# Criss-cross attention on one core: column energies that read k in place with a stride, and GpSimd copies of q alone

## The chip, the cores and the metric

The kernel runs on 1 core of one Trainium2 chip. The metric is device time in microseconds (us); lower is better. Engines are named as the profile names them: PE is TensorE's matmul, PEld its weight load, DVE VectorE, ACT ScalarE, POOL GpSimd, SP the engine that issues most DMAs. An engine's name with a q (SPq, ACTq) is its queue.

## The reference, cut to what matters

For each of 8 images of 512 channels and 96 x 96 pixels, q and k (64 channels each) and v (512 channels) are projected from x. Each pixel then attends to its own row and its own column, with one softmax over both:

```python
N, C, H, W = (8, 512, 96, 96); CQK = C // 8
q = jnp.einsum('nchw,oc->nohw', x, wq) + bq[None, :, None, None]
k = jnp.einsum('nchw,oc->nohw', x, wk) + bk[None, :, None, None]
v = jnp.einsum('nchw,oc->nohw', x, wv) + bv[None, :, None, None]
e_row = jnp.einsum('ncyx,ncyi->niyx', q, k)
e_col = jnp.einsum('ncyx,ncix->niyx', q, k)
e_col = jnp.where(diag, NEG, e_col)            # diag: the pixel itself
attn = jax.nn.softmax(jnp.concatenate([e_row, e_col], axis=1), axis=1)
a_row, a_col = (attn[:, :w], attn[:, w:])
out = jnp.einsum('niyx,ncyi->ncyx', a_row, v) + jnp.einsum('niyx,ncix->ncyx', a_col, v)
return gamma * out + x
```

## The kernel before, in words

Everything is on one core, and each engine has its own program written out by hand; semaphores order them. An image is worked in 24 blocks (NB) of 4 lines (L), 384 pixels (BL) each. A loop over images does two things one after the other: `weights(k)`, which turns the energies of image k into attention weights, and then 24 `project` blocks of image k+1, between which the 192 averaging steps of image k (`step`) are spread. The first image is projected ahead of the loop; the last image's weights and steps come behind it.

In `project`, TensorE multiplies x, split into two 16-bit halves, with the weights. q and k come out together, q on partitions 0 to 63 and k on partitions 64 to 127, and ScalarE keeps them in `qk_all` (L527), 128 partitions by 9216 pixels of fp32, stored row after row. A second copy of the block's k on partitions 0 to 63 (`k_low`, L530) serves the row energies (L918). The values of the last two blocks are not computed there but inside `weights` (`late_values`): 24 groups of three matmuls of 512 columns (L898), four groups ahead of the first column block and one ahead of each of the next twenty. Every fourth of them closes a chunk, which ScalarE (`value_hi`, L545) and VectorE (`value_lo`, L697) then take out of PSUM.

`weights(k)` begins with the column energies, the stage that the change touches. It runs over 24 blocks i of 4 columns:

- GpSimd copies the 4 columns of `qk_all`, q and k, into `qk_col` (L458). In `qk_all` the pixels of a column lie 96 elements (384 bytes) apart; in `qk_col` they are contiguous. The ring has two buffers, so copy i waits for the energies of i - 2 (`s_ec`).
- VectorE copies k from partitions 64 to 127 of `qk_col` to partitions 0 to 63 of `k_col` (L751), also a ring of two. `column_k(i + 1)` stands ahead of block i's other VectorE work.
- TensorE waits for `k_col` (`s_kcol`) and, from block 4 on, for the exponentials of block i - 4 (`s_cexp`), since the energies have four PSUM banks. It writes the diagonal's mask with one bf16 matmul of 384 columns (L974), then adds four fp32 matmuls of 96 columns, one for each column of the image (L978); q is the stationary operand, k the moving one. An fp32 matmul is two passes, each with a weight load, so eight PE records a block.
- VectorE takes the negative maximum (L788). For even blocks ScalarE does the exponential out of PSUM, line by line (L589). For odd blocks VectorE subtracts the maximum (L794), ScalarE does one exponential (L596), and VectorE sums (L755). Each engine takes its instructions in order, so a block's work can stand behind a `value_lo`, or behind what is prepared here for the next image: `block_amax` (L672, ahead of block 10), small powers (block 14) and a scale (block 17) on VectorE, `split_hi` (L520, behind block 19) on ScalarE. The last image has none of these.

When the last sum is there, TensorE transposes maxima and sums (L987, L988), VectorE joins row and column factors (L810 to L831), and GpSimd scales the exponentials block by block (L464, L470), with transposes (L1000, L1011) and splits behind it. Then the averaging steps of image k can begin.

The buffers `qk_col` and `k_col` lie in the same memory as the ring of v lines (`v_slot`), which the averaging steps use. SP loads the first v lines once all 24 blocks of energies are done (L403).

The lines that the change and the argument touch: L454 to L459 (GpSimd's loop), L523 to L531 (`keep_qk`), L747 to L778 (VectorE's copies), L965 to L980 (TensorE's loop).

Of the kernel before, what the change touches and what calls it, by code (L numbers as in the profile page):

```python
# [5 lines left out]
F32 = mybir.dt.float32  # L6
# [7 lines left out]
P = 128  # L14
N, C, H, W = 8, 512, 96, 96
CQ = C // 8
S = 96
CH = C // P
L = 4
BL = L * S  # L20
NB = S // L
# [15 lines left out]
RT = 8  # L37
LATE = 2
RX = 12
STEPS = 2 * NB  # L40
PER_IMAGE = CH * STEPS
SEED = 1
# [37 lines left out]
def ge(eng, sem, value):  # L80

    if not isinstance(value, int) or value > 0:
        eng.wait_ge(sem, value)


def criss_cross(nc, x, wqkT, bqk, wvT, bv, gamma, out):
    ctx = ExitStack()
    with ctx:
# [3 lines left out]
        def sem(name):  # L92
            return ctx.enter_context(nc.semaphore(name))
# [55 lines left out]
        V_IN = nc.lookup_mloc(v_in).addr  # L149
        v_slot = [nc.alloc_sbuf_tensor_at(f"v_slot{i}", [S, L, 2, P], F16, offset=V_IN + i * L * 2 * P * 2)  # L150
                  for i in range(VR)]
        qk_col = [nc.alloc_sbuf_tensor_at(f"qk_col{i}", [P, BL], F32, offset=V_IN + i * BL * 4) for i in range(2)]
        k_col = [nc.alloc_sbuf_tensor_at(f"k_col{i}", [CQ, BL], F32, offset=V_IN + (2 + i) * BL * 4)
                 for i in range(2)]


        QK_ALL, X_RING = nc.lookup_mloc(qk_all).addr, nc.lookup_mloc(x_ring).addr
# [63 lines left out]
        s_rst = [sem(f"row_exp_stored{i}") for i in range(2)]  # L221

        s_colqk = sem("qk_column_ready")
        s_kcol = sem("k_column_ready")
        s_ec = sem("col_energy_ready")
        s_nmc = sem("col_neg_max_ready")
        s_csub = sem("col_energy_shifted")
# [29 lines left out]
        s_out = sem("output_ready")  # L257
        s_ost = [sem(f"output_stored{i}") for i in range(RR)]
        s_passed = sem("waits_passed")

        CHAIN, MAX_AT, COL_FACTOR_AT = 11, 4, 10

        def alone(eng):

            eng.sem_inc(s_passed, 1)
# [162 lines left out]
        @block.gpsimd  # L428
        def _(pool):
            pool.memset(ident[:, :], 0.0).then_inc(s_id0, 1)  # L430
            pool.memset(ident_bf[:, :], 0.0).then_inc(s_id0, 1)
            pool.memset(neg_diag[:, :, :], 0.0).then_inc(s_id0, 1)
            pool.memset(c_x, X_SCALE).then_inc(s_rows, 1)
            pool.memset(c_v, V_SCALE).then_inc(s_rows, 1)
            pool.memset(c_one, 1.0).then_inc(s_rows, 1)
            pool.memset(one, 1.0).then_inc(s_rows, 1)
            pool.memset(unit_row[:, 0:1], X_SCALE).then_inc(s_rows, 1)
            pool.wait_ge(s_id0, 3)
            pool.affine_select(out=ident[:, :], in_=ident[:, :], compare_op=ALU.not_equal, fill=1.0, base=0,
                               pattern=[[-1, P]], channel_multiplier=1).then_inc(s_id, 1)  # L440
            pool.affine_select(out=ident_bf[:, :], in_=ident_bf[:, :], compare_op=ALU.not_equal, fill=1.0, base=0,
                               pattern=[[-1, S]], channel_multiplier=1).then_inc(s_id, 1)
            pool.affine_select(out=neg_diag[:, :, :], in_=neg_diag[:, :, :], compare_op=ALU.not_equal, fill=NEG,
                               base=0, pattern=[[0, L], [-1, S]], channel_multiplier=1).then_inc(s_id, 1)
            pool.sem_inc(s_out, SEED)

            qk_by_col = qk_all[:, :].rearrange("p (y x) -> p x y", x=S)

            def weights(k):
                pool.wait_ge(s_qkev, k * (2 * NB) + 2 * NB)  # L450
                alone(pool)
                pool.wait_ge(s_bmm, k * PER_IMAGE + SEED)
                alone(pool)
                for i in range(NB):  # L454
                    if i >= 2:
                        pool.wait_ge(s_ec, k * NB + (i - 1))
                        alone(pool)
                    pool.tensor_copy(qk_col[i % 2][:, :].rearrange("p (l y) -> p l y", l=L),  # L458
                                     qk_by_col[:, i * L:(i + 1) * L, :]).then_inc(s_colqk, 1)  # L459
                pool.wait_ge(s_colf, k + 1)  # L460
                alone(pool)
                for i in range(NB):
                    part = col_exp[:, i * BL:(i + 1) * BL].rearrange("p (l n) -> p l n", l=L)
                    pool.tensor_tensor(part, part,  # L464
                                       col_factor[:, i * L:(i + 1) * L].unsqueeze(2).to_broadcast([S, L, S]),
                                       ALU.mult).then_inc(s_cw, 1)
                for i in range(NB):
                    part = col_exp[:, i * BL:(i + 1) * BL].rearrange("p (l n) -> p l n", l=L)
                    pool.wait_ge(s_rin[i % RX], k * (16 * NB // RX) + (i // RX + 1) * 16)
                    pool.tensor_tensor(part, part,  # L470
                                       row_factor[:, i * L:(i + 1) * L].unsqueeze(2).to_broadcast([S, L, S]),
                                       ALU.mult).then_inc(s_rw, 1)

            def step(k, g, row, j):
                if not row:
                    return
                pool.wait_ge(s_resin[j % RR], k * (16 * CH * NB // RR) + 16 * (g * (NB // RR) + j // RR + 1))
                alone(pool)
                pool.wait_ge(s_rsum, k * (CH * NB) + (SEED + g * NB + j + 1))
                pool.tensor_tensor(kept[:, j * BL:(j + 1) * BL], res[:, j % RR, :], kept[:, j * BL:(j + 1) * BL],  # L480
                                   ALU.add).then_inc(s_out, 1)

            def step_last(n):
                at = slice(n % NB * BL, (n % NB + 1) * BL)
                pool.wait_ge(s_reslast[n % RT], 16 * (n // RT + 1))
                alone(pool)
                pool.wait_ge(s_rsum, (N - 1) * (CH * NB) + (SEED + n + 1))
                pool.tensor_tensor(kept[:, at], res_last[n % RT][:, :], kept[:, at], ALU.add).then_inc(s_out, 1)

            with pool.Fori(1, N) as m:  # L490
                weights(m - 1)
                for b, g, row, js in slots():
                    for j in js:
                        step(m - 1, g, row, j)
            weights(N - 1)
            for n in range(CH * NB):
                step_last(n)

        @block.scalar
        def _(act):  # L500
# [22 lines left out]
            def keep_qk(m, b):  # L523
                act.wait_ge(s_qk, m * NB + (b + 1))
                if b == 0:
                    ge(act, s_colqk, m * NB)
                act.activation(qk_all[:, b * BL:(b + 1) * BL], qk_ps, ACT.Identity, scale=sc_tab[:, b, 2:3],  # L527
                               bias=bqk_sb[:, 0:1]).then_inc(s_qkev, 1)
                ge(act, s_er, m * NB + b)
                act.activation(k_low[:, :], qk_ps[CQ:P, :], ACT.Identity, scale=sc_tab[CQ:P, b, 2:3],  # L530
                               bias=bqk_sb[CQ:P, 0:1]).then_inc(s_qkev, 1)  # L531
# [96 lines left out]
        def _(dve):  # L628
# [115 lines left out]
                    row_max(m, b)  # L744

            def weights(k, more):
                def column_k(i):  # L747
                    if i >= 2:
                        dve.wait_ge(s_ec, k * NB + (i - 1))
                    dve.wait_ge(s_colqk, k * NB + (i + 1))  # L750
                    dve.tensor_copy(k_col[i % 2][:, :], qk_col[i % 2][CQ:P, :]).then_inc(s_kcol, 1)  # L751

                def column_sum(i):
                    dve.wait_ge(s_cexp, k * NB + (i + 1))
                    dve.tensor_reduce(col_sum[:, i * L:(i + 1) * L],  # L755
# [16 lines left out]
                dve.wait_ge(s_u, 2 * k + 2)  # L772
                dve.wait_ge(s_grow, 3 * k + 3)

                column_k(0)
                for i in range(NB):
                    if i + 1 < NB:
                        column_k(i + 1)  # L778
                    if more and i == 10:
                        block_amax(k + 1, 0)  # L780
                    if more and i == 14:
# [82 lines left out]
        def _(pe):  # L864
# [99 lines left out]
            def weights(k, more):  # L964
                for i in range(NB):  # L965
                    for b, j, c in late_values(i):
                        values(k, b, j, c)
                    if i == 0:
                        pe.wait_ge(s_rexp, k * NB + NB)
                        pe.wait_ge(s_out, k * (CH * NB) + SEED)  # L970
                    if i >= 4:
                        pe.wait_ge(s_cexp, k * NB + (i - 3))
                    pe.wait_ge(s_kcol, k * NB + (i + 1))
                    pe.matmul(e_ps[i % 4], ident_bf[:, :], neg_diag[:, :, :].rearrange("p l n -> p (l n)"),  # L974
                              start=True, stop=False)
                    for r in range(L):
                        line = slice(r * S, (r + 1) * S)
                        last = pe.matmul(e_ps[i % 4][:, line], qk_col[i % 2][0:CQ, line], k_col[i % 2][:, line],  # L978
                                         start=False, stop=r == L - 1)
                    last.then_inc(s_ec, 1)  # L980
                    if more and i == 13:
                        turn_amax(k + 1, 0)
                    if more and i == 15:
                        spread_scale(k + 1, 0)
# [69 lines left out]
```

## Time and profile before

| | us |
|---|---|
| median of 3 runs | 4227.85 |
| fastest and slowest run | 4226.72, 4243.6 |
| the profiled execution | 4255.63 |
| its span | 4253.8 |
| column energies of the eight images, first mask to the first instruction behind the last sum, together | 437.79 |

The rows come from one profiled execution. Its span runs from the first to the last record; 1.8 us lie around it. Start times are us from the span's start. "Idle before" is the time that an engine stood still ahead of an instruction, with what ended the wait behind an arrow. PEclk is the TensorE clock that was granted, as a share of the full 2.4 GHz; its two levels are 1.2 and 2.4 GHz. Matmul records overlap, since the next begins while the last is still draining, so the pace of a sequence is read from its starts, not from the sum of durations.

### The profile page before, as it was taken

The page shows a single profiled execution, that of the slowest core. Times are in us where ns is not written, and L with a number is a line of the kernel's source. Part 1 is how long each engine was busy: PE and PEld are TensorE (multiplying, and loading weights), DVE is VectorE, ACT ScalarE, POOL GpSimd, SP SyncE. Part 2 cuts the span into 40 slices and gives each one's busy share as a digit, 9 for nine tenths or more (in the row PEclk, how much of TensorE's full clock was granted, in tenths as well). Part 3 has the DMA queues.
Part 4 walks back from the last instruction along what each step waited for, and adds up shares of the span by engine and source line. Part 5 has one row for each costly group of instructions (what it writes and reads, how often), then busy time and mean ns, then how long its engine had stood idle before and what let it go on. Part 6 is the DMA issues. An engine that isn't in the chain of part 4 may idle for free.

```text
span 4253.8 us, 101501 instructions
## 1 busy us (share of the span) xinstructions
PE 3706.4 (87%) x33072; PEld 2347.1 (55%) x33072; DVE 2580.7 (61%) x4191; ACT 1884.0 (44%) x4339; POOL 1326.2 (31%) x1359
## 2 busy tenths in 40 slices
PE   7998999899998899988999799988999889998845
PEld 3445555555555555555555465555655555555634
DVE  4557655566565666666666666666656575566724
ACT  3555444344444544445444454444444454444511
POOL 0004222342223422243222442225322252223534
PEclk9997999759999799997999889997999979999767
DMA  4543989629987399964999569993889829887699
GB/s 124 154 129 96 282 272 283 210 69 283 281 277 232 102 283 282 282 197 140 288 290 281 157 195 292 278 287 112 249 272 292 263 79 280 278 282 226 163 294 298
DMA packets 1064979, 971.25 MB, mean 228 GB/s; under 512 B 68048, under 2 KB 990160, under 8 KB 1064400
## 3 DMA queue, kind: packets, MB, share of 16 engines
q1 hardware_dynamic: 963024, 813.17, 62.5%
q10 hardware_dynamic: 101376, 151.01, 11.5%
q8 instruction: 284, 4.65, 0.4%
q14 instruction: 295, 2.42, 0.2%
HBM read 633.61 MB, written 330.30 MB: 227 GB/s over the span
## 4 chain that ended last, share of the span: by engine, by line
PE 32%; DMA 20%; DVE 19%; issue 12%; ACT 8%; SPq 7%; POOL 2%; DVEq 0%; ACTq 0%; POOLq 0%
DMA v_slot<-v_dram 13%; PE bank L898 11%; PE bank L945 8%; DVE xl L690 5%; DMA res<-in_x 4%; PE bank L1011 4%; ACT row_st L538 3%; DVE v_st L697 3%; PE bank L1000 3%; DVE x_amax L672 3%; ACT v_st L545 2%; PE bank L978 2%; DMA res_last<-in_x 2%; PE bank L889 2%; SPq L351 2%
## 5 line engine op out<-in xcount | busy, mean ns | idle before, releaser
L480 POOL TENSOR_TENSOR kept<-res,kept 128x384 f32<-128x384 f32 x672 | 766.1, 1145 | 2116.2 <-DMA res<-in_x 1605.7
L898 PE MATMUL bank<-wv_hi,xh 128*128 128x512 f16 x2304 | 900.1, 391 | 14.1 <-issue 14.1
L898 PE MATMUL bank<-wv_lo,xh 128*128 128x512 f16 x2304 | 895.1, 389 | 0.0
L898 PE MATMUL bank<-wv_hi,xl 128*128 128x512 f16 x2304 | 893.9, 388 | 0.0
L697 DVE SCALAR_TENSOR_TENSOR v_st<-bank,v_st 128x512 f16<-128x512 f32 x576 | 394.9, 686 | 738.9 <-ACT v_st L545 738.7
L720 DVE TENSOR_SCALAR kept<-bank,u_col,gbv 128x384 f32<-128x384 f32 x384 | 351.8, 930 | 486.5 <-PE bank L945 395.2
L545 ACT ACTIVATE v_st<-bank 128x512 f16<-128x512 f32 x576 | 345.9, 601 | 652.3 <-PE bank L898 651.3
L945 PE MATMUL bank<-roww_hi,v_slot 96*128 96x96 f16 x5376 | 443.4, 209 | 157.0 <-DMA v_slot<-v_dram 149.7
L554 ACT ACTIVATE kept<-bank,gbv,u_col 128x384 f32<-128x384 f32 x384 | 373.2, 1001 | 426.2 <-PE bank L945 275.7
L714 DVE SCALAR_TENSOR_TENSOR kept<-bank,u_row,kept 128x384 f32<-128x384 f32 x768 | 449.3, 608 | 170.1 <-PE bank L945 166.7
L538 ACT ACTIVATE row_st<-bank,stats 96x96 f32<-96x96 f32 x768 | 248.9, 330 | 658.6 <-DVE stats L704 658.6
L945 PE MATMUL bank<-colw_hi,v_slot 96*128 96x96 f16 x5376 | 443.2, 208 | 104.4 <-ACT kept L554 53.3
L945 PEld LDWEIGHTS bank<-colw_hi,v_slot 96*128 96x128 f16 x5376 | 379.9, 98 | 217.5 <-ACT kept L554 86.8
L945 PEld LDWEIGHTS bank<-roww_hi,v_slot 96*128 96x128 f16 x5376 | 374.5, 99 | 206.7 <-issue 74.3
L945 PE MATMUL bank<-roww_lo,v_slot 96*128 96x96 f16 x2688 | 393.6, 208 | 0.0
L945 PE MATMUL bank<-colw_lo,v_slot 96*128 96x96 f16 x2688 | 392.7, 207 | 0.0
L898 PEld LDWEIGHTS bank<-wv_hi,xl 128*128 128x128 f16 x2304 | 229.0, 99 | 288.9 <-issue 26.4
L690 DVE SCALAR_TENSOR_TENSOR xl<-x_ring,sc_tab,xh 128x1536 f16<-128x1536 f32 x192 | 384.4, 2002 | 5.1 <-ACT xh L520 4.9
L520 ACT ACTIVATE xh<-x_ring,sc_tab 128x1536 f16<-128x1536 f32 x192 | 302.4, 1575 | 174.4 <-DVE sc_tab L686 174.1
L898 PEld LDWEIGHTS bank<-wv_hi,xh 128*128 128x128 f16 x2304 | 228.0, 99 | 197.6 <-issue 33.0
L672 DVE TENSOR_REDUCE x_amax<-x_ring 128x1 f32<-128x1536 f32 x192 | 333.3, 1736 | 5.2 <-DMA x_ring<-in_x 5.0
L458 POOL COPY qk_col<-qk_all 128x384 f32<-128x384 f32 x192 | 161.5, 843 | 542.9 <-ACT k_low L530 296.1
(124 smaller groups left out, 5873.9 us busy)
## 6 DMA issues: line engine op xcount, KB each, us to landing
v_slot<-v_dram SPq DMA_DIRECT2D x1344, 192.0 KB, 4.0
x_ring<-in_x ACTq DMA_DIRECT2D x192, 768.0 KB, 6.8
v_dram<-v_st SPq DMA_DIRECT2D x576, 256.0 KB, 4.5
out<-kept SPq DMA_DIRECT2D x768, 192.0 KB, 5.0
res<-in_x SPq DMA_DIRECT2D x672, 192.0 KB, 5.0
v_last<-v_dram SPq DMA_DIRECT2D x192, 192.0 KB, 5.6
row_exp_dram<-row_st SPq DMA_DIRECT2D x192, 144.0 KB, 4.8
kept<-row_exp_dram SPq DMA_DIRECT2D x192, 144.0 KB, 2.3
```

The source lines that it names most:

```text
L480: pool.tensor_tensor(kept[:, j * BL:(j + 1) * BL], res[:, j % RR, :], kept[:, j * BL:(j + 1) * BL], ALU.add).then_inc(s_out, 1)
L520: act.activation(xh[:, b % 2, :, :].rearrange("p c n -> p (c n)"), x_ring[:, b % XR, :], ACT.Copy, scale=sc_tab[:, b, 0:1]).then_inc(s_xh, 1)
L538: last = act.activation(row_st[:, b % 2, r * S:(r + 1) * S], er_ps[:, r * S:(r + 1) * S], ACT.Exp, bias=row_nmax[:, at:at + 1], accum_out= ...
L545: act.activation(v_st[:, j, :, 0, :], v_ps[(b * GR + j) % 2].rearrange("p (g c) -> p g c", g=CH), ACT.Copy, scale=1.0 / P_SCALE).then_inc( ...
L554: act.activation(kept_by_col[:, j * L:(j + 1) * L, :], b_ps[j % 3].rearrange("p (l n) -> p l n", l=L), ACT.Identity, scale=u_col[:, 0:1], ...
L672: dve.tensor_reduce(x_amax[:, b % 2:b % 2 + 1], x_ring[:, b % XR, :], AX.X, ALU.max, apply_absolute_value=True).then_inc(s_amax, 1)
L690: dve.scalar_tensor_tensor(out=xl[:, b % 2, :, :].rearrange("p c n -> p (c n)"), in0=x_ring[:, b % XR, :], scalar=sc_tab[:, b, 0:1], in1=x ...
L697: dve.scalar_tensor_tensor(out=v_st[:, j, :, 1, :], in0=v_ps[(b * GR + j) % 2].rearrange("p (g c) -> p g c", g=CH), scalar=1.0 / P_SCALE, ...
L714: dve.scalar_tensor_tensor(out=kept[:, at], in0=b_ps[j % 3], scalar=u_row[:, j:j + 1], in1=kept[:, at], op0=ALU.mult, op1=ALU.add).then_in ...
L720: dve.tensor_scalar(kept_by_col[:, j * L:(j + 1) * L, :], b_ps[j % 3].rearrange("p (l n) -> p l n", l=L), u_col[:, 0:1], gbv[:, g:g + 1], ...
L898: last = pe.matmul(v_ps[(b * GR + j) % 2], v[:, b % 2, c, j * P:(j + 1) * P], w[:, c, :], start=c == 0 and i == 0, stop=c == CH - 1 and i ...
L945: mm = pe.matmul(b_ps[j % 3][:, r * S:(r + 1) * S], v[:, r, half, :], a[:, j * L + r, :], start=i == 0, stop=i == 2)
```

## The change

TensorE reads k where it lies in `qk_all`, with a stride of 96 elements, as the moving operand. Both operands of a matmul must be on the same partitions, so GpSimd now copies q alone, from partitions 0 to 63 to partitions 64 to 127 of `q_col`. That ring has four buffers in place of two, in the memory of the former four buffers. VectorE's copies and their semaphore are removed; TensorE waits for GpSimd's copy directly. GpSimd waits for its own last output addition (`s_out`) ahead of its first copy, and for its own copies (`s_colqk`) ahead of the factor. ScalarE's overwriting of `qk_all` in the next image waits for the energies (`s_ec`) in place of the copies.

```diff
+QR = 4
-        qk_col = [nc.alloc_sbuf_tensor_at(f"qk_col{i}", [P, BL], F32, offset=V_IN + i * BL * 4) for i in range(2)]
-        k_col = [nc.alloc_sbuf_tensor_at(f"k_col{i}", [CQ, BL], F32, offset=V_IN + (2 + i) * BL * 4)
-                 for i in range(2)]
+        q_col = [nc.alloc_sbuf_tensor_at(f"q_col{i}", [P, BL], F32, offset=V_IN + i * BL * 4) for i in range(QR)]
...
+        qk_by_col = qk_all[:, :].rearrange("p (y x) -> p x y", x=S)
...
                 pool.wait_ge(s_bmm, k * PER_IMAGE + SEED)
                 alone(pool)
-                for i in range(NB):
-                    if i >= 2:
-                        pool.wait_ge(s_ec, k * NB + (i - 1))
+                pool.wait_ge(s_out, k * (CH * NB) + SEED)
+                alone(pool)
+                for i in range(NB):
+                    if i >= QR:
+                        pool.wait_ge(s_ec, k * NB + (i - QR + 1))
                         alone(pool)
-                    pool.tensor_copy(qk_col[i % 2][:, :].rearrange("p (l y) -> p l y", l=L),
-                                     qk_by_col[:, i * L:(i + 1) * L, :]).then_inc(s_colqk, 1)
+                    pool.tensor_copy(q_col[i % QR][CQ:P, :].rearrange("p (l y) -> p l y", l=L),
+                                     qk_by_col[0:CQ, i * L:(i + 1) * L, :]).then_inc(s_colqk, 1)
+                pool.wait_ge(s_colqk, k * NB + NB)
+                alone(pool)
...
                 if b == 0:
-                    ge(act, s_colqk, m * NB)
+                    ge(act, s_ec, m * NB)
...
-                def column_k(i):
-                    if i >= 2:
-                        dve.wait_ge(s_ec, k * NB + (i - 1))
-                    dve.wait_ge(s_colqk, k * NB + (i + 1))
-                    dve.tensor_copy(k_col[i % 2][:, :], qk_col[i % 2][CQ:P, :]).then_inc(s_kcol, 1)
...
-                column_k(0)
-                for i in range(NB):
-                    if i + 1 < NB:
-                        column_k(i + 1)
+                for i in range(NB):
...
-                    pe.wait_ge(s_kcol, k * NB + (i + 1))
+                    pe.wait_ge(s_colqk, k * NB + (i + 1))
...
-                        last = pe.matmul(e_ps[i % 4][:, line], qk_col[i % 2][0:CQ, line], k_col[i % 2][:, line],
-                                         start=False, stop=r == L - 1)
+                        last = pe.matmul(e_ps[i % 4][:, line], q_col[i % QR][CQ:P, line],
+                                         qk_by_col[CQ:P, i * L + r, :], start=False, stop=r == L - 1)
```

## Rows read from the trace of the kernel before

**Rows 1.** The page's first part: busy time and share of each engine.

```profile
span 4253.8 us, 101501 instructions
...
PE 3706.4 (87%) x33072; PEld 2347.1 (55%) x33072; DVE 2580.7 (61%) x4191; ACT 1884.0 (44%) x4339; POOL 1326.2 (31%) x1359
```

**Rows 2.** Table of stretches: column energies of images one, two, three, five and eight.

```profile
core 0: us, PE busy (x) PEld busy (x) DVE busy (x) ACT busy (x) POOL busy (x), PEclk, DMA share, GB/s
303.87:356.01 52.14, 43.84 (x283) 27.04 (x281) 40.99 (x81) 27.41 (x115) 18.59 (x22) 0.92 0.21 67
821.30:897.74 76.44, 73.54 (x282) 43.29 (x282) 40.15 (x83) 26.91 (x114) 18.57 (x22) 0.51 0.12 37
1361.79:1413.92 52.13, 43.85 (x283) 27.04 (x281) 40.97 (x82) 27.40 (x115) 18.57 (x22) 0.92 0.21 68
...
2381.26:2433.76 52.50, 44.21 (x283) 27.20 (x281) 41.00 (x81) 27.40 (x115) 18.60 (x22) 0.92 0.19 62
...
3914.68:3962.86 48.18, 41.49 (x280) 25.64 (x279) 38.67 (x77) 25.94 (x114) 18.52 (x22) 0.96 0.15 45
```

**Rows 3.** View of line L751: who waited for VectorE's k copy (us, times).

```profile
  PEld bank L974: 59.5, 53
  PE bank L974: 39.6, 47
```

**Rows 4.** Order of time on PE, third image: start, us, line, operation [idle before].

```profile
1364.66 0.39 PE L898 MATMUL bank<-wv_hi,xh 128*128 128x512 f16 x1
1364.89 0.38 PE L898 MATMUL bank<-wv_lo,xh 128*128 128x512 f16 x1
...
1365.32 0.33 PE L974 MATMUL bank<-neg_diag,ident_bf 96*96 96x384 bf16 x1
1365.58 0.92 PE L978 MATMUL bank<-k_col,qk_col 64*96 64x96 f32 x8
1366.43 0.39 PE L898 MATMUL bank<-wv_hi,xh 128*128 128x512 f16 x1
...
1373.06 0.36 PE L974 MATMUL bank<-neg_diag,ident_bf 96*96 96x384 bf16 x1 [0.53 <-DVE k_col L751]
...
1406.87 0.55 PE L974 MATMUL bank<-neg_diag,ident_bf 96*96 96x384 bf16 x1 [2.87 <-DVE k_col L751]
```

**Rows 5.** Order of time on VectorE and ScalarE, end of the third stage.

```profile
1402.74 1.56 ACT L520 ACTIVATE xh<-x_ring,sc_tab 128x1536 f16<-128x1536 f32 x1
...
1404.82 0.69 DVE L697 SCALAR_TENSOR_TENSOR v_st<-bank,v_st 128x512 f16<-128x512 f32 x1 [2.15 <-ACT v_st L545]
...
1410.99 0.55 DVE L788 TENSOR_REDUCE stats<-bank 96x4 f32<-96x384 f32 x1 [0.87 <-PE bank L978]
...
1412.72 0.55 DVE L755 TENSOR_REDUCE stats<-kept 96x4 f32<-96x384 f32 x1 [0.59 <-ACT kept L596]
```

**Rows 6.** Groups by shape, third stage: count | busy us, mean ns | idle before.

```profile
L458 POOL COPY qk_col<-qk_all 128x384 f32<-128x384 f32 x24 | 20.2, 843 | 28.2 <-PE bank L978 25.6 <-issue 2.6
L751 DVE COPY k_col<-qk_col 64x384 f32<-64x384 f32 x24 | 10.8, 451 | 0.9
```

**Rows 7.** Order of time on PE and VectorE, last image's stage.

```profile
3926.04 0.33 PE L974 MATMUL bank<-neg_diag,ident_bf 96*96 96x384 bf16 x1 [0.62 <-ACT kept L589]
...
3956.90 0.33 PE L974 MATMUL bank<-neg_diag,ident_bf 96*96 96x384 bf16 x1 [1.49 <-DVE k_col L751]
```

**Rows 8.** Views of single lines: duration ns min/median/max, first and last start, shape.

```profile
L530 ACT ACTIVATE k_low<-bank,bqk_sb,sc_tab x192: 667/667/672, 38.5 to 3901.0; 64x384 f32<-64x384 f32 x192
L480 POOL TENSOR_TENSOR kept<-res,kept x672: 987/996/2637, 445.7 to 3910.5; 128x384 f32<-128x384 f32 x168
L554 ACT ACTIVATE kept<-bank,gbv,u_col x384: 965/1005/1036, 409.3 to 4220.0; 128x384 f32<-128x384 f32 x192
L527 ACT ACTIVATE qk_all<-bank,bqk_sb,sc_tab x192: 661/666/672, 37.8 to 3900.3; 128x384 f32<-128x384 f32 x192
L720 DVE TENSOR_SCALAR kept<-bank,u_col,gbv x384: 898/931/953, 409.1 to 4220.7; 128x384 f32<-128x384 f32 x192
L714 DVE SCALAR_TENSOR_TENSOR kept<-bank,u_row,kept x768: 595/608/620, 443.8 to 4239.9; 128x384 f32<-128x384 f32 x192
```

**Rows 9.** Order of time, start of the second image's stage.

```profile
821.30 0.36 PE L974 MATMUL bank<-neg_diag,ident_bf 96*96 96x384 bf16 x1 [1.47 <-DVE k_col L751]
```

**Rows 10.** Order of time on PE: energy passes, first stage (high clock), second (low).

```profile
306.39 0.41 PE L978 MATMUL bank<-k_col,qk_col 64*96 64x96 f32 x3
306.56 0.24 PE L978 MATMUL bank<-k_col,qk_col 64*96 64x96 f32 x1
...
828.62 0.52 PE L978 MATMUL bank<-k_col,qk_col 64*96 64x96 f32 x2
828.78 0.36 PE L978 MATMUL bank<-k_col,qk_col 64*96 64x96 f32 x1
```

More of the change, by code:

```diff
@@ L223, in criss_cross @@
         s_colqk = sem("qk_column_ready")
-        s_kcol = sem("k_column_ready")
         s_ec = sem("col_energy_ready")
@@ L445, in _ @@
             pool.sem_inc(s_out, SEED)
-            qk_by_col = qk_all[:, :].rearrange("p (y x) -> p x y", x=S)
             def weights(k):
```

## Prediction

> **What bounds the kernel now.** The page comes first. TensorE is busy for 87% of the span and is the engine of record, VectorE for 61%, ScalarE for 44%, GpSimd for 31% [rows 1]. A share over the whole span says little here, because the change touches one stage only: the column energies, which run once per image, eight times in all. So the second view is the table of stretches, one from the first mask matmul of each image's stage to the first VectorE instruction behind its last sum. Six stretches hold 52.1 to 52.5 us, that of the last image 48.2; the second holds 76.4 at a granted clock of 0.51, where the others have 0.92 to 0.96 [rows 2]. All of it is 438 us of 4253.8, so 10% of the span bounds what this change can move.
>
> Nothing else is in flight that these stretches wait for: the DMA share is 0.12 to 0.21. What follows them (transposes of the sums, the factor chain on VectorE, GpSimd's scaling) starts only when the stage is over, so a stage that ends earlier moves the rest of the image earlier by the same time.
>
> The third view is who waits for whom. TensorE waited 47 times, 39.6 us in all, with the mask matmul for VectorE's copy k_col, and its weight loads 53 times, 59.5 us [rows 3]. The order in time of one ordinary stage (the third) shows where. Most iterations run without a gap: value matmuls at 1364.66, mask at 1365.32, energies at 1365.58, the next values at 1366.43, a period of 1.77 us that is TensorE work from end to end. At six iterations (that of 1373.06 stands for them) the mask waits 0.2 to 0.8 us for k_col, and late in the stage once for 2.87 us [rows 4]. The copy itself is 0.35 us; it is late because VectorE works in order, and in front of it stand a value_lo that waits for ScalarE, a maximum and a sum. The 2.87 us have one cause: ScalarE does the next image's split (L520, 1.56 us) before the last value_hi, VectorE sits 2.15 us in the value_lo behind it, and k_col for the iteration after that is queued behind [rows 5].
>
> **The change, part by part.**
>
> *VectorE's 192 copies go.* Their mean in the stage is 451 ns [rows 6], 24 per stage, 10.8 us of VectorE time. As VectorE was not the steady bound, what counts is the wait of TensorE. I redo the third stage, in us from its first mask (1361.79). TensorE alone: first mask and energies 1.1; twenty iterations of 1.76; 0.4 for two small steps of the next image; so the energies of iteration 20 are done at 36.7, and three more without values, 1.14 each, end at 40.1. In the trace they end at 49.2 (1410.95). Next question: does another wait take over? VectorE per four iterations without copies: four maxima, two subtractions and two sums of about 0.58 each with their gaps, 4.6, one wait for ScalarE of about 1.1 (a 0.52 exponential and a 0.57 value_hi), one value_lo at 0.65: 6.4, against 7.04 for TensorE. So VectorE is level again each four iterations; block_amax (1.75) and the small powers (about 1.1) are repaid by the slack of 0.65 per four, and TensorE may run up to four energies ahead (four banks). Its wait on the exponential of four iterations ago is thus not reached.
>
> *What is late next* is the end of the stage. Iteration 19's energies are done at 35.0; maximum and subtraction to 36.2, exponential to 36.7, ScalarE's split to 38.2, value_hi to 38.7, where value_lo starts. In the trace it starts at 43.0 (1404.82) [rows 5]: 4.3 earlier. From there to the end of the last sum the trace takes 8.45 us (1404.82 to 1413.27) [rows 5]; two k copies leave it (0.3 each, as they overlap) and two VectorE waits for TensorE, 0.73 and 0.87, since the energies are then all there: 6.25. Sum for a stage: 4.3 + 2.2 = 6.5 us. Seven such stages, the second counted at the high clock, give 45. The last image has no split and no block_amax; its waits are 0.6 us in each group of four and 1.49 and 0.26 at the end [rows 7]. The same working gives its last sum at 42.9 where the trace has 47.5 (3914.68 to 3962.15): 4.6. Together 50 us.
>
> *GpSimd copies 64 partitions instead of 128*, and shifts them. The copy takes 841 ns [rows 6], and its time goes with 384 elements a partition, so I leave it. Ring of four: it may run four ahead of a period of 1.76, so a copy up to 1.7 us would stay hidden. A GpSimd copy between partitions is not in the trace. Below: 0.84 as now (ScalarE's k_low moves 64 partitions to others in the 667 ns that its twin in place takes [rows 8]). Above: GpSimd's slowest row on 384 elements, 2.64 us [rows 8], which would pace the stage, 24 x 2.64 = 63 us. I take 0.84, as the nearest operation, a shifted copy, shows no surcharge.
>
> *The added waits.* GpSimd's wait on s_out stands behind its own additions in program order; only the completion of the last one is new, and TensorE has twelve value matmuls to do meanwhile, which hides it; in the second stage, where TensorE waited 1.47 us [rows 9], the last addition was over long before. The wait on s_colqk stands in front of a wait for the column factor that comes some 7 us later: nothing. ScalarE's keep_qk now waits for s_ec, complete long before the next image's first block: nothing. SP's v loads hang on the last s_ec and issue some 9 us earlier; their first user comes after the transposes: nothing, and no DMA is added.
>
> *k is read in place, 384 bytes from column to column.* This decides the sign. No moving operand with a stride is in the trace. An energy pass of 96 columns costs (0.41 - 0.245) / 2 = 0.083 us at the high clock (2.4 GHz), 0.87 ns a column, and 0.16 us, 1.67 ns a column, at the low one (1.2 GHz) [rows 10]. Eight passes make an iteration.
> - Lower end, nothing. Value matmuls stream 512 two-byte columns in 0.22 us (1364.66 to 1364.89) [rows 4], 0.42 ns each. If a strided column costs a second access of that pace, 0.84 ns, it hides under the 0.87 that the pass takes anyway.
> - Upper end. ScalarE's write at this stride takes 1005 ns for 384 elements, the same operation with a contiguous output 666: 0.88 ns more per element; VectorE 931 against 608, 0.84 more [rows 8]. If that comes on top of 0.87, a pass gains 85 ns, doubles, and an iteration gains 0.68.
> - Between: 0.42 + 0.85 = 1.27 ns, 38 ns more per pass, 0.30 per iteration.
>
> The ScalarE and VectorE rows are writes on other paths; the value matmul is a read on the very path. I take the lower end, with little margin, and keep both. Break-even lies where 20 iterations give back 6.5 us: 0.32 us per iteration, 40 ns per pass.
>
> The Trainium skill has a rule that speaks against this step: "Advanced Engine Details and Errata", section "Memory Cachelines", says that SBUF has 16-byte lines, that a line needs two hits to absorb its latency, and that an access pattern with a new line at each access pays. It gives no size for TensorE; the ScalarE and VectorE rows agree with it on writes, no run here shows it on a moving operand, and with their 0.88 ns it would make the sum that of rival A.
>
> **Sum.** The profiled execution took 4255.63 us, span 4253.8 and 1.8 around it. It contains the second stage at the low clock, 24.3 us longer than its neighbour [rows 2]; the median of the runs, 4227.85, is 27.8 below it, so I take the runs to be without such a stage. There, the mask waited 1.47 us behind the two copies in series [rows 9]; without VectorE's copy this shrinks to some 0.5, and I expect that stage at the high clock. 4255.6 - 24.3 - 50 = 4181; from the median, 4227.9 - 50 = 4178. I say 4180.
>
> **Rivals.**
> - *A: the stride doubles the energy pass.* An iteration takes 1.76 + 0.68 = 2.44. Twenty of them add 13.6 us before the end of the stage, less the 6.5: 7.1 longer, seven times 50; in the last image TensorE ends at 39.8 + 24 x 0.68 = 56.1, the sum 2.4 later, 11 longer. 4228 + 61 = 4289. For it: both other engines pay at this stride. Against: 0.42 ns a column on the path itself. It decides from 40 ns per pass on; a stage at the low clock would hide most of it, since a column takes 1.67 ns there.
> - *B: partial price,* about 38 ns per pass: gain and loss cancel, 4227.
> - *C: GpSimd's shifted copy is slow* and paces the ring: above 1.76 us it turns the gain round; at 2.64, 63 + 3 against 52, 14 x 8 = 112 more, 4340. Against: ScalarE's shifted copy.
> - *D: the change takes no wait away,* because PE waits next for exponentials: 4228. VectorE's 6.4 against 7.04 speaks against it; it shares B's chance.
>
> **Numbers.** Forecast 0.49, A 0.31, B and D 0.16, C 0.04. The likeliest is 4180; its own range is 4165 (waits at the starts go too, some 2 us a stage) to 4200 (VectorE does not quite keep level, half the 6.5 lost in places). A reaches to 4300 with its 85 ns. Range 4165 to 4300. Under 0.5%, 21 us, a measurement of this kernel hardly tells from no change; so faster 0.49, same 0.16, slower 0.35.
>
> **What would show it.** In the profile after: energy passes still 0.083 us apart at the high clock (forecast) or near 0.17 (A); iterations of 1.76 with no wait of the mask; stages of 45 to 46 us, the last of 43.6; a GpSimd copy of about 0.84 us. Mask matmuls waiting for GpSimd mean C, for ScalarE's exponentials D. It is wrong if the passes grow by more than 40 ns, or if stages fall to the low clock, 24 us each.

## The result, and the profile after

The changed kernel takes 4280.86 us (median of 4 runs, 4278.89 to 4296.8) where the kernel before, on the same chip, takes 4227.28: a ratio of 1.0149, 95% interval 1.0112 to 1.0186. It is slower by 54 us, and I had forecast 4180. The profiled execution took 4279.31 us, with a span of 4277.5.

The page's first part and the table of stretches of the changed kernel, from the first mask matmul of a stage to VectorE's first instruction behind its last sum (us, busy time of each engine, granted clock, DMA share, GB/s), for images one, two, three, four and eight:

```profile
span 4277.5 us, 101287 instructions
...
PE 3780.6 (88%) x33072; PEld 2416.5 (56%) x33072; DVE 2504.7 (59%) x3999; ACT 1881.6 (44%) x4339; POOL 1323.6 (31%) x1359
```

```profile
core 0: us, PE busy (x) PEld busy (x) DVE busy (x) ACT busy (x) POOL busy (x), PEclk, DMA share, GB/s
305.27:364.01 58.74, 56.37 (x283) 37.29 (x282) 31.17 (x60) 27.32 (x115) 16.70 (x20) 0.94 0.18 60
824.72:882.90 58.18, 55.81 (x283) 37.05 (x282) 31.20 (x60) 27.32 (x115) 16.70 (x20) 0.97 0.18 56
1342.86:1401.60 58.74, 56.37 (x283) 37.25 (x281) 31.16 (x59) 27.31 (x115) 18.17 (x22) 0.94 0.17 54
1859.28:1921.70 62.42, 60.05 (x283) 38.69 (x282) 31.29 (x60) 27.38 (x115) 16.87 (x21) 0.82 0.16 51
...
3930.25:3988.60 58.35, 55.89 (x280) 36.87 (x279) 29.22 (x55) 25.91 (x114) 16.72 (x20) 0.94 0.12 36
```

VectorE has 192 instructions fewer than in [rows 1], and 10 us less in a stage than in [rows 2]. TensorE's instructions are the same in number, yet its busy time in the first stage has gone from 43.84 to 56.37 us, nearly the whole stretch. A stage of 52.1 us has become one of 58.2 to 58.7, with TensorE busy almost throughout: the waits are gone, and something on TensorE costs more than they did. The second stage has the high clock (0.97 where [rows 2] have 0.51); the fourth, and the seventh likewise, fell to 0.82 and took 3.7 us more.

What TensorE still waits for in and just ahead of the first stage (engine, line, releaser, us in all, times, longest):

```profile
PE bank L979 <- DVE stats L750: 2.4, 1, 2.4
PE bank L910 <- ACT k_low L531: 1.5, 1, 1.5
```

No mask matmul of this stage waits. Over all eight stages the masks wait five times, 1.0 us in all, twice for GpSimd's copy of q and three times for ScalarE, in place of the 47 waits and 39.6 us of [rows 3]. The first line stands at the end of the stage, the second before it.

The order of time on TensorE, an ordinary iteration and the end of the first stage (start, us):

```profile
310.12 0.33 PE L966 MATMUL bank<-neg_diag,ident_bf 96*96 96x384 bf16 x1
310.38 1.54 PE L970 MATMUL bank<-qk_all,q_col 64*96 64x96 f32 x8
311.85 0.39 PE L890 MATMUL bank<-wv_hi,xh 128*128 128x512 f16 x1
...
312.51 0.33 PE L966 MATMUL bank<-neg_diag,ident_bf 96*96 96x384 bf16 x1
312.77 1.54 PE L970 MATMUL bank<-qk_all,q_col 64*96 64x96 f32 x8
...
358.95 0.56 PE L966 MATMUL bank<-neg_diag,ident_bf 96*96 96x384 bf16 x1
359.43 1.60 PE L970 MATMUL bank<-qk_all,q_col 64*96 64x96 f32 x8
```

From mask to mask it is 2.39 us where [rows 4] have 1.77. The eight energy passes take 1.47 us up to the next value matmul (310.38 to 311.85) where they took 0.85 (1365.58 to 1366.43): 0.62 more, 77 ns a pass on the mean of the eight. The last two rows are at the low clock, as the mask shows (0.56 for 0.33): there eight strided passes take 1.60, no more than contiguous ones at that clock (0.16 us apart [rows 10]).

The pace from pass to pass, at the high clock, in the first of these iterations:

```profile
311.08 0.50 PE L970 MATMUL bank<-qk_all,q_col 64*96 64x96 f32 x2
...
311.58 0.34 PE L970 MATMUL bank<-qk_all,q_col 64*96 64x96 f32 x1
```

Three passes lie between these starts, 0.50 us: one begins some 165 ns after the other, where [rows 10] have 85.

The views of the energy line and of GpSimd's copy (count, then duration in ns: shortest, median, longest; first and last start; shape):

```profile
L970 PEld LDWEIGHTS bank<-qk_all,q_col x1536: 155/176/282, 305.6 to 3985.1; 64*96 64x96 f32 x192
L970 PE MATMUL bank<-qk_all,q_col x1536: 336/339/473, 305.6 to 3985.2; 64*96 64x96 f32 x192
...
L457 POOL COPY q_col<-qk_all x192: 809/835/844, 300.7 to 3977.6; 64x384 f32<-64x384 f32 x192
```

GpSimd's shifted copy of 64 partitions costs what the copy of 128 in place did, 835 ns against 843 [rows 6]. The term for it held; the one for the strided read didn't.

Theory S, then: TensorE pays 77 ns on every pass whose operand is read 384 bytes from column to column. The rival that the runs had to exclude is the place: the passes now read partitions 64 to 127 of an array that GpSimd reads at the same time.

### The profile page after: what moved, and what is told of

Its sections match the earlier page's. It is cut to its first block, busy times and chain, and to the rows that moved or that the text cites. A ratio compares the mean times of both kernels' runs of the same rounds, so it can differ in the third digit from the quotient of the medians.

```text
span 4277.5 us, 101287 instructions
## 1 busy us (share of the span) xinstructions
PE 3780.6 (88%) x33072; PEld 2416.5 (56%) x33072; DVE 2504.7 (59%) x3999; ACT 1881.6 (44%) x4339; POOL 1323.6 (31%) x1359
## 4 chain that ended last, share of the span: by engine, by line
PE 38%; DMA 19%; DVE 15%; issue 11%; SPq 7%; ACT 7%; POOL 2%; DVEq 0%; ACTq 0%; POOLq 0%
DMA v_slot<-v_dram 14%; PE bank L890 13%; PE bank L937 8%; PE bank L970 7%; DVE xl L691 5%; PE bank L1003 4%; ACT row_st L539 3%; DVE v_st L698 3%; PE bank L992 3%; DVE x_amax L673 3%; DMA res<-in_x 3%; PE bank L881 2%; SPq L350 2%; ACT v_st L546 2%; DMA res_last<-in_x 2%
## 5 line engine op out<-in xcount | busy, mean ns | idle before, releaser
L457 POOL COPY q_col<-qk_all 64x384 f32<-64x384 f32 x192 | 158.7, 833 | 570.5 <-ACT k_low L531 297.7
```

## The experiments

**Same partitions, neighbouring columns.** The changed kernel with one line altered:

```diff
-  qk_by_col[CQ:P, i * L + r, :]
+  qk_all[CQ:P, (i * L + r) * S:(i * L + r + 1) * S]
```

> The changed kernel, with one edit: the moving operand of an energy matmul is 96 neighbouring columns of qk_all on k's partitions instead of every 96th column. It thus reads the k of a row in place of the k of a column, so the column energies and all that follows from them have other values; the amount of work, the partitions, the ring and every wait are the same. Theory S (the stride is the price: 77 ns on each pass of 96 columns): passes 0.083 us apart at the high clock, an iteration of 1.76 us, stages of 45 to 46 us, a time of about 4180. Rival R (not the stride but the place: TensorE reads qk_all on partitions 64 to 127 while GpSimd reads the same array): passes stay at 0.16 us, the time stays at 4281.

Measured: 4160.21 us beside 4217.06 for the kernel before, ratio 0.9872 (0.9829 to 0.9915). Its stages, images one, three and eight:

```profile
303.99:349.40 45.41, 40.83 (x283) 25.75 (x281) 30.48 (x59) 27.34 (x115) 16.94 (x21) 0.97 0.27 86
1306.40:1351.80 45.40, 40.82 (x283) 25.81 (x282) 30.50 (x60) 27.33 (x115) 17.08 (x21) 0.95 0.24 75
...
3812.90:3856.50 43.60, 40.39 (x280) 25.41 (x278) 28.58 (x54) 25.88 (x114) 17.68 (x22) 0.99 0.17 51
```

These are the stages that I had forecast for the change, 45 to 46 us and 43.6 for the last. So the removed waits are worth 6.7 us a stage (52.1 less 45.4) and 4.6 in the last, the partitions and GpSimd cost nothing, and the stride alone takes it back.

**The kernel before, with a strided moving operand.** All copies stay; k_col becomes the stationary operand, and q is read in place on the lower partitions:

```diff
-  pe.matmul(e_ps, qk_col[i % 2][0:CQ, line], k_col[i % 2][:, line], ...)
+  pe.matmul(e_ps, k_col[i % 2][:, line], qk_by_col[0:CQ, i * L + r, :], ...)
```

> The kernel before, with all its copies and their waits, and one edit: the energy matmul takes the copied k_col as its stationary operand and q in place from qk_all, every 96th column, as the moving one. The energies come out transposed, so the output has other values; nothing else moves but the wait of the next image's first keep_qk, which goes to the energies. Theory S (the stride is the price, whichever operand and partitions it is on): passes of 0.16 us; an iteration of 1.76 + 0.62 = 2.38 us, under which VectorE's copies and their waits disappear, so stages of 58 to 59 us as in the changed kernel and about 4280; if the waits of before stay on top of it, about 4227 + 50 + 45 = 4320. Rival R (k's partitions are the price): passes 0.083 us apart, 4227 as before.

Measured: 4288.08 us beside 4217.06, ratio 1.0155 (1.0118 to 1.0193). Two iterations of its first stage:

```profile
314.81 1.54 PE L977 MATMUL bank<-qk_all,k_col 64*96 64x96 f32 x8
...
317.20 1.54 PE L977 MATMUL bank<-qk_all,k_col 64*96 64x96 f32 x8
...
319.59 1.54 PE L977 MATMUL bank<-qk_all,k_col 64*96 64x96 f32 x8
```

The same 1.54 us and the same period of 2.39 on the other partitions and with VectorE's copies still there. Its first stage takes 60.4 us: under slower passes the copies' waits are nearly hidden, only one mask of that stage still waits, once for 1.6 us. Its seventh stage ran at the low clock (0.51) and took 77.2 us, so a whole stage at that clock occurs with strided passes too.

**The stride on the stationary operand.** The changed kernel with q and k exchanged, so that the weight load reads in place:

```diff
-  pool.tensor_copy(q_col[i % QR][CQ:P, :], qk_by_col[0:CQ, i * L:(i + 1) * L, :])
+  pool.tensor_copy(k_col[i % QR][0:CQ, :], qk_by_col[CQ:P, i * L:(i + 1) * L, :])
-  pe.matmul(e_ps, q_col[i % QR][CQ:P, line], qk_by_col[CQ:P, i * L + r, :], ...)
+  pe.matmul(e_ps, qk_by_col[0:CQ, i * L + r, :], k_col[i % QR][0:CQ, line], ...)
```

> The changed kernel with the parts of q and k exchanged: GpSimd copies k to q's partitions into the ring of four (the same 64 x 384 copy), and q is read in place with the stride of 96 columns as the stationary operand. The reference's whole computation is done. Theory S1 (only the moving read pays for the stride, or a strided weight load of 64 x 96 pays but is hidden under the pass before it): passes 0.083 us apart, stages of 45 to 46 us, about 4180. Theory S2 (the weight load pays 77 ns too and is not hidden): the load of before is no longer than its pass, so load and pass then alternate at 0.16 us and the time stays near 4280. Between the two, if a part of the load's price shows.

Measured: 4280.62 us beside 4217.06, ratio 1.0143 (1.0105 to 1.0180): S2. The energy line's view:

```profile
L970 PEld LDWEIGHTS bank<-k_col,qk_all x1536: 234/255/259, 304.4 to 3991.0; 64*96 64x96 f32 x192
L970 PE MATMUL bank<-k_col,qk_all x1536: 323/325/476, 304.4 to 3991.2; 64*96 64x96 f32 x192
```

The load takes 79 ns more at its shortest (234 against 155 in the changed kernel, whose loads are contiguous). It is not hidden: eight passes again take 1.55 us in the order of time. Which operand is strided hardly matters: the three stages that kept the high clock take 58.3 to 58.7 us, as in the changed kernel. The other five of this profile fell to the low clock in part (0.82 in the first) and took 62.8 to 62.9.

**The curve of the stride.** Each iteration of a stage has a form of its own:

```diff
+  forms = [lambda o, r, i: pe.matmul(o, q_col[...], qk_all[CQ:P, 0:95 * s + 1:s], ...),  # s = 1, 2, 3, 4, 6, ... 96
+           ...]
-  last = pe.matmul(e_ps[i % 4][:, line], q_col[i % QR][CQ:P, line], qk_by_col[CQ:P, i * L + r, :], ...)
+  last = forms[i](e_ps[i % 4][:, line], r, i)
```

> A measurement of the disputed read by itself, inside the changed kernel: each of the 24 iterations of a stage has energy matmuls of its own form, so the column energies and the output are not the reference's. Iterations 0 to 10: four-byte moving operand with a stride of 1, 2, 3, 4, 6, 8, 16, 32, 48, 64, 96 elements. 11 to 14: contiguous moving operand, stationary operand with a stride of 2, 4, 16, 96. 15 to 19: 192 two-byte columns in one pass with a stride of 1, 2, 4, 8, 10. 20 and 21: four-byte moving operand on the lower partitions, stride 1 and 96. 22 and 23: stride broken up, 24 groups of 4 neighbours and 6 groups of 16 neighbours. Read is the pace from pass to pass at the high clock. Theory L (a price per 16-byte line, as the Trainium skill's page 'Advanced Engine Details and Errata', section 'Memory Cachelines', tells it): four-byte passes 0.083 us at stride 1, rising to 0.16 at stride 4 and the same from there to 96; groups of 4 neighbours dear, groups of 16 cheap; two-byte passes of 192 columns 0.08 us at stride 1 and dear from stride 8 on, by 192 x 1.67 = 0.32 us if the price is a time per read. Rival D (any stride pays, whatever its size): 0.16 from stride 2 on and both group forms near 0.083. Rival F (the price grows with the distance, far strides alone pay): strides of 4 to 16 still near 0.083.

The order of time on TensorE, first stage for the strides (L958 to L961 are strides 1, 2, 3 and 4 of four bytes, L968 is 96; L974 to L976 are 2, 4 and 8 of two bytes), second stage for the broken strides (L978 is contiguous, L979 stride 96, L980 groups of four, L981 groups of sixteen), third stage for the low clock:

```profile
304.68 0.92 PE L958 MATMUL bank<-qk_all,q_col 64*96 64x96 f32 x8
...
306.44 0.92 PE L959 MATMUL bank<-qk_all,q_col 64*96 64x96 f32 x8
...
308.21 1.27 PE L960 MATMUL bank<-qk_all,q_col 64*96 64x96 f32 x8
...
310.33 1.59 PE L961 MATMUL bank<-qk_all,q_col 64*96 64x96 f32 x8
...
327.19 1.54 PE L968 MATMUL bank<-qk_all,q_col 64*96 64x96 f32 x8
...
340.44 0.54 PE L974 MATMUL bank<-wv_hi,wv_lo 64*96 64x192 f16 x4
...
341.83 0.86 PE L975 MATMUL bank<-wv_hi,wv_lo 64*96 64x192 f16 x4
...
343.53 1.53 PE L976 MATMUL bank<-wv_hi,wv_lo 64*96 64x192 f16 x4
...
865.45 0.92 PE L978 MATMUL bank<-qk_all 64*96 64x96 f32 x8
866.58 1.54 PE L979 MATMUL bank<-qk_all 64*96 64x96 f32 x8
868.35 0.92 PE L980 MATMUL bank<-qk_all 64*96 64x96 f32 x8
869.49 1.44 PE L981 MATMUL bank<-qk_all 64*96 64x96 f32 x8
...
1372.78 1.59 PE L978 MATMUL bank<-qk_all 64*96 64x96 f32 x8
1374.79 1.60 PE L979 MATMUL bank<-qk_all 64*96 64x96 f32 x8
1376.80 1.59 PE L980 MATMUL bank<-qk_all 64*96 64x96 f32 x8
```

Worked out from such rows: eight passes of 96 four-byte columns take 0.92 us at strides 1 and 2, 1.27 at 3, 1.59 at 4, and 1.53 to 1.61 at every stride from 6 to 96. Against stride 1 that is nothing, 0.35 and 0.67 us, and 0.62 at 96. One number fits it nearly: 0.16 us for 96 columns at stride 96 is 1.67 ns for each 16-byte line that is read (1.72 with the 165 ns between starts). At stride 2 a line serves two columns, 0.83 ns each, under the array's 0.87; at stride 3 three lines serve four, 1.25 ns, 0.38 more, 37 ns on a pass by the sum and 44 in the rows; from stride 4 on every column has a line of its own. Groups of four neighbours, which share a line, cost what contiguous ones do. Two-byte columns say the same: 192 columns four times take 0.54 us at stride 2, 0.86 at 4, where two share a line, and 1.53 at 8, where each has its own; the last difference from stride 2, 0.99 us over 768 columns, is 1.29 ns on top of the 0.42 of [rows 4], 1.71. A price per line holds. D falls at stride 2, which is free, and F at stride 4, which pays in full. Two points of theory L as I had put it before the run failed, and both were slips against its own sum: groups of four were expected dear and cost nothing, and two-byte columns were expected to pay from stride 8 on and pay from stride 4, since two columns at the array's 0.42 ns don't fill a line's 1.67. Groups of sixteen stood in the last iteration of a stage, where the clock was falling, so their 1.44 tells nothing. Loads with strides of 2, 4 and 96 on the stationary operand (first stage: 0.95, 1.65 and 1.55 us for eight passes) step at the same place.

The Trainium skill, page "Advanced Engine Details and Errata", section "Memory Cachelines", has this rule (16-byte lines, two hits to absorb the latency, a penalty for a new line at each access). For four-byte columns the trace agrees: free at two hits (stride 2), dear at one. For two-byte columns two hits are not enough: stride 4 has two columns in a line and takes 0.86 us against 0.54, so there the measurement decides. The size, about 1.7 ns a line at the high clock, comes from these runs; at the low one it is no more than that, as the strided passes there take no longer (1.60 us for eight) than the contiguous ones (1.59).

**A stride that should be free, and one that should break even.** The whole kernel at a stride of 2, then of 3:

```diff
-  qk_by_col[CQ:P, i * L + r, :]
+  qk_all[CQ:P, i * L + r:i * L + r + 191:2]     # and 286:3 in the second run
```

> The changed kernel, with the moving operand of every energy matmul read at a stride of 2 elements in place of 96: the numbers read are not k's column, so the output is not the reference's; work, waits and partitions are the same. Theory L (each 16-byte line costs a read of 1.67 ns, shared by the columns that follow one another in it): two columns a line make 0.83 ns a column, hidden under the array's 0.87, as my prediction had wrongly assumed for a stride of 96: stages of 45.5 us and the time of the run with neighbouring columns, about 4160. Rival (what costs is being strided, and the curve's iteration at this stride was too short to show it): over 4200.

Measured: 4174.36 us beside 4226.18, ratio 0.9888 (0.9856 to 0.9921). Its stages take 45.8 to 45.9 us, the last 43.9, where neighbouring columns gave 45.4 and 43.6. The strided pattern as such costs 0.3 to 0.5 us a stage, next to nothing.

> The same with a stride of 3 elements: four columns lie in three lines, so the output is again not the reference's. Theory L: 3/4 x 1.67 = 1.25 ns a column, 0.38 more than the array's 0.87, 37 to 44 ns on a pass (the one iteration of the curve had 1.19 us for eight passes against 0.85, 42 ns a pass), 0.34 us an iteration: 192 iterations make 65 us on top of 4160, about 4225. That is my prediction's break-even (40 ns on a pass) and its rival B, so this run also tests the sum on either side of the stride: the time of the kernel before, within 0.5%. Rival (the removed waits are worth less than 50 us, or the passes hide part of the rest): 4260 or more, or under 4200.

Measured: 4228.79 us beside 4226.18, ratio 1.0007 (0.9981 to 1.0033). Its first and third stage, to be held against the 52.1 of [rows 2]:

```profile
304.20:356.60 52.40, 49.47 (x283) 32.24 (x282) 31.06 (x60) 27.32 (x115) 16.68 (x20) 0.95 0.22 69
1324.70:1377.10 52.40, 49.43 (x283) 32.22 (x282) 31.07 (x60) 27.32 (x115) 17.16 (x21) 0.95 0.21 66
```

At 44 ns a pass gain and loss cancel to 0.3 us in these stages; in the last, where less waiting was removed, 51.7 us stand against 48.2. Dose and effect go together over the three runs: nothing, 44 and 77 ns on a pass (strides 2, 3 and 96) give stages of 45.8, 52.4 and 58.7 us.

**Both operands copied by GpSimd.** If the wait is worth removing and the stride is not worth taking, GpSimd can copy both:

```diff
+  half, slot = slice(i % 2 * CQ, i % 2 * CQ + CQ), i // 2 % 2
+  pool.tensor_copy(q_col[slot][half, :], qk_by_col[0:CQ, i * L:(i + 1) * L, :]).then_inc(s_colqk, 1)
+  pool.tensor_copy(k_col[slot][half, :], qk_by_col[CQ:P, i * L:(i + 1) * L, :]).then_inc(s_kcol, 1)
   ...
+  pe.matmul(e_ps, q_col[slot][half, line], k_col[slot][half, line], ...)
```

> Both operands contiguous and no copy on VectorE: GpSimd copies q and k of an iteration, one after the other, 64 x 384 each, to the same 64 partitions, even iterations to the lower half and odd ones to the upper half of two slots, which makes a ring of four in the same space; each of the two copies has a semaphore of its own. The reference's whole computation is done. Theory S: the two copies take 2 x 0.835 = 1.67 us, less than the 1.76 us of an iteration, so GpSimd keeps ahead; passes 0.083 us apart, stages of 46 to 47 us (the run with neighbouring columns had 45.4 in its first stage; the first energies come one copy, 0.8 us, later), and 7 to 10 us more than the 4160 of that run: about 4170. Rival (GpSimd's two copies with their waits take over 1.76 us an iteration and pace the stage): each 0.1 us above 1.76 adds 2.4 us to a stage, 19 us to the time; at 1.9 us, about 4190.

Measured: 4174.96 us beside 4219.96, ratio 0.9904 (0.9875 to 0.9933). Its copies, and all that TensorE waited for in the first stage:

```profile
320.97 0.84 POOL L460 COPY q_col<-qk_all 64x384 f32<-64x384 f32 x1
321.87 0.83 POOL L462 COPY k_col<-qk_all 64x384 f32<-64x384 f32 x1
322.76 0.86 POOL L460 COPY q_col<-qk_all 64x384 f32<-64x384 f32 x1
```

```profile
PE bank L987 <- DVE stats L756: 2.7, 1, 2.7
PE bank L973 <- POOL k_col L462: 0.9, 2, 0.6
```

A pair takes 1.79 us from start to start (320.97 to 322.76), not 1.67, since some 0.05 us lie between copies; that is 0.03 over the iteration's 1.76, and TensorE catches up with the ring only at the last two masks. The stages take 45.4 to 45.7 us. This version does the reference's whole computation and beats both kernels: its ratio to the kernel before is 0.990, where the changed one's is 1.015.

**The split moved behind the last exponential.** On top of that:

```diff
-                    if more and i == 19:
-                        split_hi(k + 1, 0)
+                if more:
+                    split_hi(k + 1, 0)
                 act.wait_ge(s_dve, k * CHAIN + MAX_AT)
```

> The kernel with two GpSimd copies, and one step moved: ScalarE's split of the next image's first block (1.56 us) goes from iteration 19 of the stage to behind its last exponential. The reference's whole computation is done. Theory S: with the copies off VectorE, the late value_hi behind that split is what the end of the stage waits for; moved, the split fills ScalarE's gap of some 2 us between the last exponential and the factor chain, and each of seven stages ends up to 1.5 us earlier: about 10 us below the kernel without the move, a ratio near 0.9975. Rival: the end of the stage is set by VectorE's queue (maximum, subtraction, sum), and the moved split now stands in front of ScalarE's two exponentials of the factor chain: no gain, or a loss of up to 1.5 x 7 = 10 us.

Measured: 4169.55 us beside 4219.96, ratio 0.9868 (0.9836 to 0.9900). The intervals of the two versions overlap, so the time doesn't tell them apart. The first stage's order of time does. VectorE without the move, then VectorE, GpSimd and TensorE with it:

```profile
343.07 0.69 DVE L704 SCALAR_TENSOR_TENSOR v_st<-bank,v_st 128x512 f16<-128x512 f32 x1 [2.54 <-ACT v_st L552]
```

```profile
341.86 0.69 DVE L704 SCALAR_TENSOR_TENSOR v_st<-bank,v_st 128x512 f16<-128x512 f32 x1 [1.07 <-ACT v_st L552]
...
346.69 0.55 DVE L786 TENSOR_REDUCE stats<-bank 96x4 f32<-96x384 f32 x1 [1.02 <-PE bank L978]
```

```profile
343.63 0.83 POOL L462 COPY k_col<-qk_all 64x384 f32<-64x384 f32 x1
```

```profile
344.60 0.53 PE L973 MATMUL bank<-neg_diag,ident_bf 96*96 96x384 bf16 x1 [0.62 <-POOL k_col L462]
345.06 1.59 PE L978 MATMUL bank<-k_col,q_col 64*96 64x96 f32 x8
```

Counted from the stage's first mask (304.28 without the move, 304.54 with it), the late value_lo starts 1.5 us earlier, and VectorE's wait for ScalarE shrinks by as much. But then VectorE waits 1.02 us for the last energies. Those are late because their mask waits 0.62 us for GpSimd's last copy of k, and because they run at the low clock (1.59 us for eight passes). GpSimd copies back to back, a pair in 1.8 us, while an iteration without values takes TensorE some 1.1: with the split gone, GpSimd's copies and the clock set the end of the stage, which comes 0.3 us earlier (45.1 against 45.4). That is neither theory as I had put it; it is the rival of the run with two copies, at the end of the stage only. The eight stages together come to 361.2 us against 364.4, 3 us of the 10 expected.

## Why the prediction was wrong, point by point

- **The step that failed is the lower end taken for the strided read**: "If a strided column costs a second access of that pace, 0.84 ns, it hides under the 0.87". The pace was that of value matmuls, 0.42 ns a column. Those columns are two bytes wide and neighbours, eight to a 16-byte line; their row shows the array's pace, and says nothing of what a line costs when it serves one column. Measured, a line costs about 1.7 ns, so a pass takes 0.16 us and not 0.083. The term was put at nothing and is 77 ns a pass, 0.62 us an iteration.
- **The bounds held the truth.** The upper end, 85 ns from ScalarE's and VectorE's writes at this stride, was 8 ns too high. Rival A, worked out with it, gave stages 7.1 us longer and 4289 us; the first stage is 6.6 longer, and the time is 4281. I gave A the smaller chance because writes are another path. That its size came so near is in part luck: A added the price of a stride to the pass, 0.87 + 0.88, while the runs show the longer of the two, as stride 2 is free and two-byte columns at stride 8 take 1.7 ns each and not 0.42 + 0.88. The Trainium skill's rule on memory lines, which the prediction cites against the step, spoke for A, and the curve shows its reason at work: a new line for each column.
- **The removed waits were sized right**: 6.5 us a stage and 4.6 in the last were forecast, 6.7 and 4.6 are what contiguous columns show. That VectorE keeps level and no wait for exponentials comes in place of the copies (rival D) held too: three such waits, 0.5 us, in the whole run.
- **Break-even** was put at 40 ns a pass; at 44 (stride 3) the ratio is 1.0007.
- **GpSimd's copy** was put at 0.84 us and is 0.835; rival C falls.
- **The second stage** came back to the high clock, as forecast, and in the profile after no mask waits at its start. That the change did this is not shown: with all of VectorE's copies still there, the run with the strided q had its second stage at the high clock too (60.1 us), and its seventh at the low one. The low clock hides the stride, as rival A's last sentence said: passes of 0.16 us with and without it. Stages at the low clock stood in the prediction as a sign of being wrong, at 24 us each; the fourth and the seventh fell to it in part and took 3.7 us more than the others, which no sum had counted.

## What to carry to other kernels

Before an operand is read in place, ask how many columns each 16-byte line serves; one of four bytes per line made TensorE's pass as slow as at half the clock, on the moving and on the stationary side alike, while two of four bytes per line were all but free (two of two bytes were not). A row whose pace another limit sets (here the array's) is no price for the resource that it leaves idle; with no row for the disputed access and a break-even in the middle of its bounds, the nearest rows that show a price count for more than a reason why it might be hidden. A copy on an engine with slack (GpSimd here) was worth more than the copy saved.

## What the runs showed of the hardware that I had not expected

- A line's price does not double when the array's clock halves: 0.16 us a strided pass at either level, while a contiguous one goes from 0.083 to 0.16.
- The price is not added to the array's own time; the longer of the two counts, as the passes at stride 2 show (0.92 us for eight, as at stride 1).
- A strided weight load of 64 x 96 is not hidden under the pass before it: 234 ns and more against 155, and the same eight passes in 1.55 us.
- The price is a little higher at strides of 4 to 8 (1.59 to 1.61 us for eight passes) than from 16 on (1.53 to 1.54); no run here says why.
